# Denominators summed over key tiles on POOL, and diagonal blocks masked there, in a fused attention and FFN kernel

## The edit

In steps 3 to 12 the units 4 to 9 get no mask matmul: after the exponentials POOL sets the entries above the diagonal of their diagonal blocks to zero with `affine_select` (`mask_prob`, three of them). POOL then adds the exponentials of key tiles 1, 2 and 3 onto those of key tile 0, in `prob` itself (`key_sums`, six additions), once PE has read units 0 to 3 for `pv`. PE multiplies the sums by ones in four matmuls (`sum_keys`) in place of the denominator matmuls of every tile. The exponentials of the next step wait for `sum_keys`. `ln_power` moves behind these in POOL's order.

```diff
--- before.py
+++ after.py
@@ -63,6 +63,9 @@
 Q8_AT = (0, 2)
 FFN_AT = (1, 3)
 
+POOL_STEPS = range(3, 13)
+MASKED = 3
+SUM_PARTS = 6
 SCORES_AT = (0, 1, 2, 4, 5, 6, 7, 9, 10, 11, 12)
 MAX_AT = 14
 
@@ -217,6 +220,8 @@
         s_m = sem("shift_loaded")
         s_T = sem("t_scores_done")
         s_exp = sem("exp_done")
+        s_pmask = sem("prob_masked")
+        s_ksum = sem("key_tiles_added")
         s_pv = sem("pv_done")
         s_dt = sem("den_transposed")
         s_dr = sem("den_reciprocal")
@@ -530,20 +535,24 @@
                     pe.wait_ge(s_exp, NST * s + v - 1)
                 bank = tp[v % 2]
                 q_st, k_st = q_stack[0:SHIFT_ROW + 1, hg % 2], k_stack[0:SHIFT_ROW + 1, hg % 2]
-                n, step = len(ST_UNITS[v]), max(1, ST_UNITS[v][-1][2] // P)
-                pe.matmul(bank[:].rearrange("p (a n) -> p a n", n=P)[:, 0:(n - 1) * step + 1:step, :],
-                          mask_q[:, N - P:N], ident_bf[:].unsqueeze(1).to_broadcast([P, n, P]), start=True, stop=False,
-                          skip_group_check=True)
-                for j, kt, lo in ST_UNITS[v]:
+                on_pool = s in POOL_STEPS and v >= HG
+                if not on_pool:
+                    n, step = len(ST_UNITS[v]), max(1, ST_UNITS[v][-1][2] // P)
+                    pe.matmul(bank[:].rearrange("p (a n) -> p a n", n=P)[:, 0:(n - 1) * step + 1:step, :],
+                              mask_q[:, N - P:N], ident_bf[:].unsqueeze(1).to_broadcast([P, n, P]), start=True,
+                              stop=False, skip_group_check=True)
+                for i, (j, kt, lo) in enumerate(ST_UNITS[v]):
                     width = N - kt * P
                     mm = pe.matmul(bank[:, lo:lo + width], k_st[:, j, kt * P:(kt + 1) * P],
-                                   q_st[:, j, kt * P:N], start=False, stop=True,
+                                   q_st[:, j, kt * P:N], start=(on_pool and i == 0), stop=True,
                                    skip_group_check=True)
                 mm.then_inc(s_T, 1)
 
             def attend(s, hg, units, need, first_chunk, last_chunk, sums=(False, True)):
 
                 pe.wait_ge(s_exp, NST * s + need)
+                if s in POOL_STEPS and not first_chunk and units[0] >= HG:
+                    pe.wait_ge(s_pmask, MASKED * (s - POOL_STEPS[0]) + (2 if need == 8 else MASKED))
                 if first_chunk and not (isinstance(s, int) and s == 0):
                     pe.wait_ge(s_att, s)
                 by_kt = {}
@@ -559,8 +568,16 @@
                             mm = pe.matmul(dst[c, kt * P:N], lhs, prob[:, u, lo:lo + N - kt * P],
                                            start=(kt == 0), stop=(last_chunk and n == len(by_kt) - 1),
                                            skip_group_check=True)
-                if True in sums:
+                if True in sums or (s in POOL_STEPS and need != 8):
                     mm.then_inc(s_pv, 1)
+
+            def sum_keys(s):
+
+                pe.wait_ge(s_ksum, SUM_PARTS * (s - POOL_STEPS[0] + 1))
+                for j in range(HG):
+                    mm = pe.matmul(dn[j * HD:(j + 1) * HD, :], ones[:], prob[:, j, :], start=True, stop=True,
+                                   skip_group_check=True)
+                mm.then_inc(s_pv, 1)
 
             def out_proj(p, t, s):
                 if t == 0:
@@ -917,8 +934,11 @@
                             scores(s, hg, SCORES_AT.index(c))
                         if c == MAX_AT:
                             transpose_max(s, hg)
-                    attend(s - 1, (hg - 1) % G, range(4, 8), 8, False, False)
-                    attend(s - 1, (hg - 1) % G, range(8, 10), 10, False, True)
+                    sums = (False,) if s - 1 in POOL_STEPS else (False, True)
+                    attend(s - 1, (hg - 1) % G, range(4, 8), 8, False, False, sums)
+                    attend(s - 1, (hg - 1) % G, range(8, 10), 10, False, True, sums)
+                    if s - 1 in POOL_STEPS:
+                        sum_keys(s - 1)
                     for k in range(5):
                         slot_work(b, hg, k, first, last)
                         t_scores(s, hg, 2 * k, more1)
@@ -928,7 +948,8 @@
                                 pe.wait_ge(s_mneg, s + 1)
                                 keep_warm(sp_[0], 2)
                             attend(s, hg, range(0, 4), 4, True, False, (False,))
-                    attend(s, hg, range(0, 4), 4, False, False, (True,))
+                    if s not in POOL_STEPS:
+                        attend(s, hg, range(0, 4), 4, False, False, (True,))
 
             pe.wait_ge(s_ident, 1)
             for t in range(TT):
@@ -990,7 +1011,7 @@
                 if s == 0 and v == 0:
                     act.wait_ge(s_wlo, G * len(W_PARTS))
                 if s > 0 and v in (0, 4, 8):
-                    act.wait_ge(s_pv, 3 * (s - 1) + v // 4 + 1)
+                    act.wait_ge(s_pv, 3 * s if s - 1 in POOL_STEPS else 3 * (s - 1) + v // 4 + 1)
                 act.activation(prob[:, v, :], tp[v % 2][:], ACT.Exp, scale=SM_SCALE).then_inc(s_exp, 1)
 
             def att_hi(s, hg):
@@ -1740,6 +1761,34 @@
                 pool.wait_ge(s_att_hi, s + 1)
                 pool.tensor_tensor(attT_lo[:, hg, :], att[:], f(attT_hi[:, hg, :]), ALU.subtract).then_inc(s_att_lo, 1)
 
+            def mask_prob(s):
+
+                diagonals = (prob[:, HG:2 * HG, 0:P], prob[:, HG:2 * HG, N - P:N],
+                             prob[:, 2 * HG:NST, :].rearrange("p u (h n) -> p (u h) n", h=2)[:, :, 0:P])
+                for i, block in enumerate(diagonals):
+                    pool.wait_ge(s_exp, NST * s + (2 * HG if i < 2 else NST))
+                    pool.affine_select(block, block, pattern=[[0, HG], [1, P]], compare_op=ALU.is_ge, fill=0.0,
+                                       base=0, channel_multiplier=-1).then_inc(s_pmask, 1)
+
+            def key_sums(s):
+
+                done = SUM_PARTS * (s - POOL_STEPS[0])
+                pool.wait_ge(s_exp, NST * (s + 1))
+                pool.wait_ge(s_pv, 3 * s + 1)
+                pool.wait_ge(s_pmask, MASKED * (s - POOL_STEPS[0] + 1))
+                for i, h in enumerate((0, 2)):
+                    acc = prob[:, h:h + 2, P:N]
+                    pool.tensor_tensor(acc, acc, prob[:, HG + h:HG + h + 2, 0:N - P], ALU.add).then_inc(s_ksum, 1)
+                for i, h in enumerate((0, 2)):
+                    acc = prob[:, h:h + 2, N // 2:N]
+                    pool.wait_ge(s_ksum, done + i + 1)
+                    pool.tensor_tensor(acc, acc, prob[:, 2 * HG + i, :].rearrange("p (h n) -> p h n", h=2),
+                                       ALU.add).then_inc(s_ksum, 1)
+                for i, h in enumerate((0, 2)):
+                    acc = prob[:, h:h + 2, N - P:N]
+                    pool.wait_ge(s_ksum, done + 2 + i + 1)
+                    pool.tensor_tensor(acc, acc, prob[:, HG + h:HG + h + 2, N - P:N], ALU.add).then_inc(s_ksum, 1)
+
             def ln_power(b):
                 pool.wait_ge(s_var, b + 1)
                 power(ln_rs[:], ln_var[:], s_rs)
@@ -1753,11 +1802,14 @@
                     s = 4 * b + hg
                     if last and hg == 2:
                         return
-                    if hg == 0 and not last:
-                        ln_power(b + 1)
                     half = hg - ffn_from(last)
                     if half == 0 and not first:
                         ffn_power(b - 1)
+                    if s - 1 in POOL_STEPS:
+                        mask_prob(s - 1)
+                        key_sums(s - 1)
+                    if hg == 0 and not last:
+                        ln_power(b + 1)
                     if half in (0, 1) and not first:
                         round_fp8(b - 1, 2 * half)
                         round_fp8(b - 1, 2 * half + 1)
```

## What the kernel has to compute

```python
B, N, D, HEADS, HD = 4, 512, 512, 16, 32
def attn(h):                        # h: layernorm(x)
    q, k, v = split(h @ w_qkv)      # 16 heads of 32
    q, k = rope(rmsnorm(q) * q_gamma), rope(rmsnorm(k) * k_gamma)
    s = where(q_idx >= k_idx, q @ k.T / sqrt(HD), -1e30)
    return (softmax(s) @ v) @ w_out
def ffn(h):                         # both operands rounded to fp8 e4m3 by
    return quant_dequant(h) @ quant_dequant(weight).T   # blocks of 128
x = x + attn(layernorm(x))
x = x + ffn(layernorm(x))
```

## The kernel as it stood

| what | before |
|---|---|
| median of 3 runs (lowest to highest) | 513.01 us (512.36 to 513.67) |
| profiled execution, and its span | 511.95 us, 510.1 us |
| PE, DVE, POOL, ACT busy | 92%, 78%, 55%, 44% |
| granted PE clock over the span | 0.999 of full speed |
| a step with hg 3 (first projection to first projection of the next) | 222.06 to 250.88 us |
| its `attend` of the step before, on PE | from 236.85 us |
| POOL in that step: end of `att_lo`; idle before its first rounding | 225.4 us; 6.60 us |
| `head_norm` ends; PE transposes its result | 252.9 us; 254.9 us |
| POOL idle before `cos_part` with hg 1 (before `ln_power` with hg 0) | 10.82 us (11.47 us) |

### Its profile

One profiled execution on the slowest core, in us unless ns is written; L12 is line 12 of the kernel. 1 busy time (PEld: TensorE's weight loads), 2 busy tenths in 40 slices (PEclk: granted clock), 3 DMA queues, 4 the chain that ended last, 5 costly groups with the idle time before them and its releaser, 6 DMA issues.

```text
span 510.1 us, 9118 instructions
## 1 busy us (share of the span) xinstructions
PE 469.3 (92%) x3274; PEld 348.0 (68%) x3274; DVE 397.1 (78%) x1029; ACT 223.2 (44%) x477; POOL 279.9 (55%) x197
## 2 busy tenths in 40 slices
PE   0998999999998999998999999998999989899997
PEld 0997667667666877575676867576686865458765
DVE  4899787967899687878794777878765688875783
ACT  2732366355444344443434445353433335354440
POOL 5276817583729182765918191774917259230362
PEclk9999999999999999999999999999999999999999
DMA  8716214423452221404551220404352041602002
GB/s 242 264 35 154 63 43 125 118 50 85 129 129 74 69 58 28 98 8 98 174 174 48 56 69 24 103 1 95 118 149 57 5 97 25 166 22 105 1 1 82
DMA packets 31901, 43.90 MB, mean 86 GB/s; under 512 B 7408, under 2 KB 12400, under 8 KB 31856
## 3 DMA queue, kind: packets, MB, share of 16 engines
q1 hardware_dynamic: 26048, 36.36, 26.5%
q10 hardware_dynamic: 5808, 6.95, 5.0%
HBM read 13.80 MB, written 4.19 MB: 35 GB/s over the span
## 4 chain that ended last, share of the span: by engine, by line
PE 58%; DVE 26%; issue 5%; POOL 4%; ACT 4%; DMA 2%; ACTq 1%; SPq 0%; POOLq 0%; DVEq 0%
PE sp L515 6%; DVE sp L1306 6%; PE gp L485 5%; PE pv L559 5%; PE tp L539 5%; PE gp L486 5%; PE dn L559 5%; PE gp L487 5%; PE tp L534 3%; PE tp L500 2%; ACT prob L994 2%; DVE qkT_lo L1295 2%; PE sp L425 2%; DVE ln_st L1258 2%; PE sp L427 1%
## 5 line engine op out<-in xcount | busy, mean ns | idle before, releaser
L1306 DVE CUSTOM_DVE_ANT_0 sp<-sp,mask_q 128x128 f32<-128x128 f32 (+3 forms) x256 | 121.4, 511 | 41.0 <-PE sp L515 39.5
L994 ACT ACTIVATE prob<-tp 128x512 f32<-128x512 f32 x150 | 83.1, 601 | 69.4 <-PE tp L539 66.9
L485 PE MATMUL gp<-wqkv_hi,hT_hi 128*128 128x384 f32 x248 | 87.6, 353 | 3.2 <-DVE x L1380 1.3
L1710 POOL TENSOR_TENSOR ss<-ss,half_neg 128x32 f32<-128x32 f32 (+1 forms) x17 | 87.9, 5169 | 2.0 <-DVE ss L1547 1.7
L486 PE MATMUL gp<-wqkv_lo,hT_hi 128*128 128x384 f32 x248 | 83.8, 338 | 0.0
L487 PE MATMUL gp<-wqkv_hi,hT_lo 128*128 128x384 f32 x248 | 83.5, 337 | 0.0
L515 PE MATMUL sp<-k_stack,q_stack 96*128 96x128 f32 (+3 forms) x256 | 75.1, 348 | 7.8 <-DVE rowmax L1306 7.3
L1719 POOL TENSOR_TENSOR rot<-qk,rope_c 128x512 f32<-128x512 f32 x30 | 39.0, 1321 | 63.6 <-ACT qk L969 59.7
L539 PE MATMUL tp<-q_stack,k_stack 97*128 97x384 f32 (+2 forms) x240 | 67.7, 361 | 0.0
L969 ACT COPY qk<-gp 128x256 f32<-128x256 f32 x62 | 23.3, 375 | 83.0 <-PE gp L487 80.9
L515 PEld LDWEIGHTS sp<-k_stack,q_stack 96*128 96x128 f32 x256 | 43.5, 189 | 23.6 <-DVE rowmax L1306 22.0
(11 more groups left out here) (253 smaller groups left out, 892.4 us busy)
## 6 DMA issues: line engine op xcount, KB each, us to landing
q_stack<-qkT_hi SPq DMA_DIRECT2D x128, 64.0 KB, 2.0
k_stack<-qkT_hi SPq DMA_DIRECT2D x100, 64.0 KB, 2.0
q_stack<-qkT_lo SPq DMA_DIRECT2D x64, 64.0 KB, 2.0
out<-x SPq DMA_DIRECT2D x16, 256.0 KB, 2.1
k_stack<-qkT_lo SPq DMA_DIRECT2D x48, 64.0 KB, 2.0
x<-in_L_attn_x SPq DMA_DIRECT2D x3, 1024.0 KB, 5.2
xh<-in_L_attn_x ACTq DMA_DIRECT2D x2, 1024.0 KB, 5.7
k_stack<-qkT_hi ACTq DMA_DIRECT2D x28, 64.0 KB, 2.1
```

The source lines that it names most:

```text
L485: pe.matmul(dst, a_hi[:, i, :], w_hi[:, i], start=(i == 0), stop=False)
L994: act.activation(prob[:, v, :], tp[v % 2][:], ACT.Exp, scale=SM_SCALE).then_inc(s_exp, 1)
L1306: ins = dve.tensor_tensor_reduce(out=src, in0=src, in1=mask_q[:, N - w:N], scale=1.0, scalar=NEG, op0=ALU.add, op1=ALU.max, accum_out=m[:, ...
L1710: pool.tensor_tensor(dst, src, half_neg[:].to_broadcast([P, src.shape[-1]]), ALU.pow).then_inc(done, 1)
```

## Measured

The kernel now needs 2.2% more time.

The kernel after took 523.84 us (median of 4 runs, 522.43 to 525.38) against 512.94 us (4 runs) for the kernel before: ratio 1.0217, 95% interval 1.0198 to 1.0235. It is 10.9 us slower.

The account below looks back on a forecast made before the run. PE was taken to bound the kernel, only just (92% busy). About 8 us saved in steps without quantisation, less 4.5 us lost in quantising ones, gave 3.5 us off 513.0: 509.5 us, between 501 and 519.

Parts of the forecast that it names:

- The stretching: Quantising steps: five or six small DVE operations take longer beside POOL's additions, 1 us a step, 4 to 5 us in all.
- The relief of PE: Denominator and mask matmuls taken from PE in ten steps: 2.8 us a step, 28 us if nothing else binds.
- the 8 us that were to stay: Five steps without quantisation: 1 to 2.3 us saved each, about 8 us, after the rotation chain takes part back.
- the masks: Six mask matmuls of about 0.25 us fewer on PE in each of ten steps: 1.5 us a step.
- The queue of POOL: Quantising steps: POOL has 30 us of work in a step of 28.8, so rotation ends late and PE waits.
- the length of the new work on POOL: Three selections of about 0.85 us and six additions of 0.76 to 1.8 us: about 10.3 us a step.
- done before PE asks: POOL starts its new work some 3.3 us into a step, ends at about 13.6; PE asks at about 15.
- The way to the other side: Quantising steps: DVE waits beside POOL 3 us each, late rotation 1 more; 20 us against 10, time 520 us; slower 0.31.
- the saving of 10 us: The gain set against 20 us of losses in the case where the kernel gets slower, 520 us.

## Review

### Why the prediction was wrong

**The main cause.** The forecast was 509.5 us, a little faster; the measured time is 523.8 us, 10.9 us slower. POOL's new selections and additions read and write 128 partitions of 256 to 768 floats just while DVE quantises between the row maxima, and several of DVE's operations stretch beside them. With PE's work left as it was, POOL's new work made the kernel 522.1 us; with powers of a few elements in its place, nearly as long and behind the same waits, it took 513.0 us, as before (512.7). The difference, 9.1 us, is what that traffic costs, directly and through the clock. With PE relieved the same exchange was worth 9.3 us (523.8 against 514.5). It sits in the quantising steps, those in which DVE and POOL also round for the FFN: with POOL's work and PE's relief only in the other steps the kernel took 513.7 us. In the run without relief two quantising steps took 31.6 and 31.2 us against 28.6 and 29.2 with powers, and the step behind them, which does not quantise, 29.07 against 29.05. (A step is one batch and one group of four heads; there are 16, and POOL does its new work in ten.)

How the 9.1 us divide is not settled, but the steps put about half of them down to the clock. Of the five quantising steps without the relief the only one at full clock in both kernels was 0.8 us longer with POOL's real work (29.91 against 29.15 us). In the other four the granted clock was 0.94 or 0.95 instead of 1.00, and they were 1.9 to 3.0 us longer. An estimate by the rate given below, 2.5 us for 6.8 us at half clock, makes 5 us of the 14 us that this kernel spent there. With PE relieved a quantising step at full clock was 2.0 us longer (30.44 us against 28.48 with powers).

**The stretching was seen and priced too low.** The prediction named it, from a small scaling that took 1.01 us instead of 0.16, and put the quantising steps at 1 us longer each, 4 to 5 us in all. The five were 10.7 us longer together in the profiled execution. At full clock, with the relief in both kernels, two of them were 1.7 and 2.2 us longer with POOL's work than with none (30.94 against 29.20, 30.44 against 28.24). The price was read from the wrong operation: the scalings did not get longer (mean 546 ns before, 483 after), as some of them had stood beside POOL's roundings before. What grew was the multiplication of a tile by its scales, from 0.69 to 1.66 us on average, and the operations on whole tiles behind it, the largest group of them from 0.52 to 0.80 us. DVE was 9.7 us busier over the kernel. This work lies in the half step where PE waits for row maxima, and row maxima wait behind these operations in DVE's order.

The row maxima themselves kept their length beside the additions (mean 510 ns against 511), and so did a subtraction that stood beside them too (682 against 683); both have one input in PSUM. The Trainium skill says in GPSIMD Engine Reference, Key points, that GpSimd shares its SBUF interfaces with VectorE and contends with VectorE's instructions in a 2-port mode or with two SBUF inputs. The trace agrees for the multiplication, which has two SBUF inputs, and for the operations with a PSUM input, which were spared; the operations on whole tiles with one SBUF input were hit as well, and no run here shows in which mode they ran. Beside a power of 1.8 us on POOL the multiplication kept its 0.69 us, so the length of POOL's instruction alone does not stretch it.

**The relief of PE was not 28 us, nor the 8 us that were to stay.** With the relief alone, and no new work on POOL, the kernel took 510.5 us against 512.5: 2.0 us. Three parts of that step failed. First, PE's busy time fell by 1.6 to 2.0 us in the steps at full clock (0.7 in the last) and not by 2.8. The term that was off is the masks, put at 1.5 us a step: put back, beside POOL's work, the six of them kept PE busy 0.4 us longer in each of the two steps that can be compared at full clock, and those steps were 0.2 us longer. Second, in the quantising steps the rest became waiting, since DVE is as late as before: 29.2 and 28.2 us against 28.7 and 28.8. Third, the clock. An estimate of the relief at full clock: one step that does not quantise took 30.74 us at clock 0.89 (relief alone) and 28.25 at 1.00 (relief with powers), 2.5 us for 6.8 us at half clock, so the 13 us at half clock of the run with the relief alone cost about 5 us, and the relief without it would be near 7 us. The 8 us were not far off for a clock that holds. In the kernel after, the five steps that were to save them were 1.8 us shorter together.

**The clock was left out altogether.** It was 0.999 before and the prediction carried it over. The time at half clock (twice the missing clock times the span) was 0 with powers and no relief, 13 us with the relief alone, 14 us with the relief and powers, 14 us with POOL's real work alone, and 30 us with both (18 to 39 us over its four executions). At the rate above 30 us cost some 11 us, an estimate and an upper one, since where PE waits for DVE a slow PE costs less. Putting the masks back on PE, which adds work and takes none away, made the kernel 3.3 us faster (520.6 us) with 21 us at half clock. So the relief, meant to save, bought nothing beside POOL's work: without it the kernel took 522.1 us, with it 523.8.

**The queue of POOL cost little by itself.** The prediction let 30 us of work in a step of 28.8 us delay the rotation (its own terms give 29.2: 18.9 us before and 10.3 new), and the chain of waits after the change seemed to confirm it. With powers nearly as long as the new work the kernel took 513.0 us, no different from before (ratio 1.0003, 0.9991 to 1.0015), with PE unrelieved. With the relief they cost 4.1 us against no work on POOL (514.5 against 510.5), at the same clock, so the queue binds a little once PE is faster. What was right: the length of the new work on POOL (10.3 us a step forecast, where its terms add up to 10.2, and 9.4 to 10.2 seen, the selections shorter than forecast), and that it is done before PE asks.

**The way to the other side** in the prediction had the mechanism: 3 us of waits for DVE and 1 us of late rotation in each quantising step, 20 us against 10 saved. That adds up to 523 us and not to the 520 it gives, and 520 itself lies outside the range of 501 to 519 us. That 523 is so near the measured 523.8 is luck: the quantising steps cost 2.1 us each on average and not 4, the saving of 10 us was 1.8, and the clock, which is in neither term, is a part of what came.

### What to carry to other kernels

Before work moves to POOL, list what DVE runs in that stretch, and look up each operation's own length beside POOL and alone: here those with two SBUF inputs, and some with one, stretched beside POOL's additions, and those with a PSUM input did not. To tell a long queue from traffic, put in instructions as long that move next to nothing. And relief of PE is worth only what its partners let through, and can cost its clock: compare the granted clock before counting saved matmuls.

### What the runs showed of the hardware that was not expected

PE was granted half clock with work at hand. The kernel after from 268 us, busy and granted clock by stretches:

```profile
268.00:275.00 7.00, 6.46 (x54) 3.41 (x52) 6.83 (x17) 3.94 (x8) 5.68 (x6) 1.00 0.44 105
275.20:282.20 7.00, 6.11 (x20) 3.72 (x20) 2.20 (x4) 2.73 (x5) 5.35 (x6) 0.53 0.28 66
```

and the same place in the kernel before:

```profile
262.00:269.00 7.00, 6.46 (x69) 3.53 (x68) 6.83 (x17) 3.93 (x8) 3.38 (x3) 1.00 0.41 99
269.00:276.00 7.00, 6.59 (x36) 4.38 (x36) 2.22 (x4) 2.69 (x5) 5.09 (x7) 1.00 0.28 68
```

PE's busy time ahead of the fall is the same, 6.46 of 7 us; it had 54 matmuls there instead of 69. What exactly brings the clock down is not shown by these runs. What they show is that each of the two changes does so by itself, PE's relief without new work on POOL and POOL's new work without the relief (0.987 each over the profiled execution, 0.999 before), and that powers in place of POOL's work, without the relief, do not (1.000).

Two more prices. A selection of 128x512 floats on POOL takes 0.61 to 0.64 us where an addition of that size takes 1.27. And POOL's own additions are longer beside DVE's quantising: with POOL's new work only in the steps without quantisation those of 512 elements took 1.29 us and those of 256 elements 0.74 us on average, in all ten steps 1.39 and 0.81 us.
